# Square and row maximum of the last layer in one VectorE instruction, sums of the clipped softmax accumulated by its product, and new orders of steps

## The diff under test

The square moves from ScalarE into one VectorE instruction that multiplies `GS` by itself, writes `H` and keeps the row maximum of the products in `am1`. The product that masks the exponentials accumulates each row's sum, and the separate reduction goes; the reciprocal now waits for the product's semaphore as before. `max3` is no longer a step of ScalarE. The digits and letters of the orders of all engines are replaced.

```diff
-        (("in3", "TVS"), ("max3", "VSG"), ("round3", "S"), ("turn3", "TS"), ("out3", "TV"))]
+        (("in3", "TVS"), ("max3", "VG"), ("round3", "S"), ("turn3", "TS"), ("out3", "TV"))]
...
 TURNS_OF = {
-    "T": ("01012021012031031010103201231023020121320312302101320212313202102133020301321321030023212133130033"
-          "21223130312020313221233302013132"),
-    "V": ("01202120310313021300221103302110212032012132302013213003213213020313213030121230322033120212313303"
-          "12"),
-    "S": ("01201023101010013210320010212310021213130223201231202101323302030123032113001232213310320033312210"
-          "301130122120323232303123021230313132"),
-    "G": ("2223330100213101221023031232303011022132331203"),
+    "T": ("10012021012031020230311021012310203012102100321310132321032302212103230301231132303200212133133030"
+          "21212333020210313212323031201323"),
+    "V": ("01202120310312320321001100213301201210321230230211323003213213020313230131202313022013301212323312"
+          "03"),
+    "S": ("01201203120030110211300022101012012031130123202313201221230332030231013123023012132310323301320123"
+          "3012021231323021303210321323"),
+    "G": ("2223330120011301220230131232030311220332130231"),
 }
...
 HEAD_OF = {
-    "T": ("jjesjejvejsjeesevesjejjevseevsejejvvjsejjeseejvseevsevesejvejjsevesjeevseesevvesjejjjvvjjj"),
-    "V": ("tcwgoscumxcxctcocwpcgcucmcciscphcivwccsccccwccacnhcivcccscccccacinhvhv"),
-    "S": ("rqddldxdqrddvdqdclddvdddhvhxcrdddddvdddhdvdhcdddvdddddkdhvhvkhh"),
+    "T": ("jeseejjvseejsveejsejjvjjesjeevsejevjvsejjeseejvseveseesvjjevjesjeveseevsjeevjseevsejvjvjjj"),
+    "V": ("wtccoxgxccucmtsocpwcgciuccmcscphcivwcccsccccwcacnhicvcccsccccacicnhvhv"),
+    "S": ("rdddqlddvddxqrqdcldddvdxhvhdcdrdddcvddddhdvhdddddvkddhdvddhvkhh"),
 }
...
-                    link(dve.tensor_reduce(am1[:, w], GS[b], AX.X, ALU.max))
-                    link(dve.tensor_tensor(am1[:, w], am1[:, w], am1[:, w], ALU.mult))
+                    link(dve.tensor_tensor_reduce(out=H[b], in0=GS[b], in1=GS[b], scale=1.0, scalar=0.0, op0=ALU.mult,
+                                                  op1=ALU.max, accum_out=am1[:, w]))
...
                         last = dve.scalar_tensor_tensor(out=P3[b][:, j, :], in0=SC[b][:, j, :],
                                                         scalar=top3[:, b, j, 0:1], in1=EX3[b][:, j, :],
-                                                        op0=ALU.is_ge, op1=ALU.mult)
+                                                        op0=ALU.is_ge, op1=ALU.mult,
+                                                        accum_out=sum2[:, b, j:j + 1])
                     last.then_inc(s["s_p3"], 1)
-                    dve.wait_ge(s["s_p3"], nth("V", ["clip3"], step, b))
-                    link(dve.tensor_reduce(sum2[:, b], P3[b], AX.X, ALU.add))
+                    dve.wait_ge(s["s_p3"], nth("V", ["clip3"], "clip3", b))
                     link(dve.reciprocal(sum2[:, b], sum2[:, b]))
...
-                if step[0] == "max3":
-                    act.wait_ge(s["s_gs"], nth("S", INS, ("in3", step[1]), b))
-                    act.wait_ge(s["s_gv"], nth("V", IN3, ("in3", step[1]), b))
-                    act.activation(H[b], GS[b], ACT.Square).then_inc(s["s_sq"], 1)
                 if step in ROUNDS:
 
-                    if step[0] == "round3":
-                        act.wait_ge(s["s_sq"], nth("S", MAX3, ("max3", step[1]), b))
                     act.wait_ge(s["s_rh"], nth("V", FULL, ("in2b" if step[0] == "round2" else "max3", step[1]), b))
```

More of the change, by code:

```diff
@@ L79 @@
 HEAD_OF = {
-    "T": ("jjesjejvejsjeesevesjejjevseevsejejvvjsejjeseejvseevsevesejvejjsevesjeevseesevvesjejjjvvjjj"),
-    "V": ("tcwgoscumxcxctcocwpcgcucmcciscphcivwccsccccwccacnhcivcccscccccacinhvhv"),
-    "S": ("rqddldxqdrddvdqdclddvdddhvhxcrdddddvdddhdvdhcdddvdddddkdhvhvkhh"),
+    "T": ("jeseejjvseejsveejsejjvjjesjeevsejevjvsejjeseejvseveseesvjjevjesjeveseevsjeevjseevsejvjvjjj"),
+    "V": ("wtccoxgxccucmtsocpwcgciuccmcscphcivwcccsccccwcacnhicvcccsccccacicnhvhv"),
+    "S": ("rdddqlddvddxqrqdcldddvdxhvhdcdrdddcvddddhdvhdddddvkddhdvddhvkhh"),
 }
```

## What the kernel has to compute

```python
def _L3_xattn_ref(x, W_qkv, W_o, beta_q, beta_k, gate, log_tau, K_mem, V_mem, clip_k):   # clip_k = 54
    D = x.shape[-1]
    scale = D ** (-0.5)
    qkv = x @ W_qkv.T
    Q = qkv[..., :D]
    alpha = jax.nn.sigmoid(gate)
    tau = jnp.exp(log_tau)
    coef = (alpha * beta_q + (1.0 - alpha) * beta_k) * scale * tau
    scores = coef * jnp.einsum('bsd,bnd->bsn', Q, K_mem)
    scores = scores - jnp.max(scores, axis=-1, keepdims=True)
    thr = jax.lax.top_k(scores, clip_k)[0][..., -1:]
    scores = jnp.where(scores < thr, -jnp.inf, scores)
    att = jax.nn.softmax(scores, axis=-1)
    out = jnp.einsum('bsn,bnd->bsd', att, V_mem)
    return out @ W_o.T

def _L3_ffn_ref(x, w1, w2):                                  # w1: 1024 x 256, w2: 256 x 1024
    def _quant_act(x):
        scale = Q_MAX / jnp.clip(jnp.max(jnp.abs(x), axis=-1, keepdims=True), EPS)
        xq = jnp.clip(jnp.round(x * scale), -Q_MAX - 1.0, Q_MAX) / scale
        return x + jax.lax.stop_gradient(xq - x)
    def bitlinear(x, w):
        return jnp.einsum('bsi,oi->bso', _quant_act(x), _quant_weight(w))
    h = bitlinear(x, w1)
    h = jnp.square(jax.nn.relu(h))
    return bitlinear(h, w2)

x = x + jnp.tanh(g_xattn[3]) * _L3_xattn_ref(_layernorm(x), ..., ctx_2048, ctx_2048, 54)
x = x + jnp.tanh(g_ffn[3]) * _L3_ffn_ref(_layernorm(x), L3_ffn_w1, L3_ffn_w2)
```

## Baseline

| | |
|---|---|
| time, median of 3 | 523.45 us |
| profiled execution, own time | 522.26 us |
| its span | 520.5 us |
| TensorE busy | 445.3 us (86%) |
| VectorE busy | 353.7 us (68%) |
| ScalarE busy | 234.1 us (45%) |
| GpSimd busy | 138.7 us (27%) |
| TensorE clock granted, mean | 0.941 |
| chain that ended last | PE 59%, DVE 21%, ACT 9% of the span |

### One profiled run, no edit

One profiled execution on the slowest core, in us unless ns is written; L12 is line 12 of the kernel. 1 busy time (PEld: TensorE's weight loads), 2 busy tenths in 40 slices (PEclk: granted clock), 3 DMA queues, 4 the chain that ended last, 5 costly groups with the idle time before them and its releaser, 6 DMA issues.

```text
span 520.5 us, 7551 instructions
## 1 busy us (share of the span) xinstructions
PE 445.3 (86%) x2718; PEld 329.1 (63%) x2718; DVE 353.7 (68%) x952; ACT 234.1 (45%) x428; POOL 138.7 (27%) x151
## 2 busy tenths in 40 slices
PE   0899999998999997889999799999979786556675
PEld 0688877546878785446666478787747565435444
DVE  6564345845921398899786762576458999899983
ACT  1200000642214285446655123446768655434896
POOL 5100000005688771031545870021001100200100
PEclk9999996999999999758999799999989998977999
DMA  7797081002588644001000200000000000000001
GB/s 259 207 391 260 1 282 40 1 1 83 212 336 292 218 177 162 1 1 40 3 2 10 73 2 0 1 0 1 0 1 1 2 1 1 0 1 0 11 31 42
DMA packets 23272, 40.98 MB, mean 79 GB/s; under 512 B 4342, under 2 KB 17273, under 8 KB 23234
## 3 DMA queue, kind: packets, MB, share of 16 engines
q1 hardware_dynamic: 21698, 36.52, 20.1%
q0 software_dynamic: 1536, 3.96, 2.2%
HBM read 32.32 MB, written 8.39 MB: 78 GB/s over the span
## 4 chain that ended last, share of the span: by engine, by line
PE 59%; DVE 21%; ACT 9%; issue 4%; DMA 3%; POOL 2%; ACTq 0%; POOLq 0%; DVEq 0%; SPq 0%
PE bank L1591 6%; PE bank L1550 6%; PE bank L1560 5%; PE bank L1791 4%; PE bank L1924 3%; PE bank L1667 3%; PE bank L1975 3%; PE bank L1938 3%; DVE top L1204 2%; PE bank L2001 2%; PE bank L1960 2%; PE bank L1771 2%; DMA y_rows<-ph,yrow 2%; DVE big L1195 2%; ACT big L1499 2%
## 5 line engine op out<-in xcount | busy, mean ns | idle before, releaser
L500 POOL TENSOR_TENSOR rstd<-ve,neghalf 128x2 f32<-128x2 f32 x32 | 23.3, 730 | 186.6 <-DVE ve L666 186.6
L1230 ACT ACTIVATE HT<-bank 128x512 f32<-128x512 f32 x18 | 10.5, 594 | 51.3 <-PE bank L1532 51.3
L1667 PEld LDWEIGHTS bank<-ph,big 128*128 128x128 f32 x256 | 30.9, 192 | 1.9 <-ACT ph L1284 0.8
L1550 PE MATMUL bank<-HM,CT 128*128 128x256 f32 x128 | 30.0, 397 | 1.2 <-DVE HM L695 1.2
L1667 PE MATMUL bank<-ph,big 128*128 128x64 f32 x256 | 30.5, 272 | 0.4 <-ACT ph L1284 0.4
L1591 PE MATMUL bank<-HT,SH 128*128 128x512 f32 x64 | 30.9, 633 | 0.0
L1390 ACT ACTIVATE HM<-bank 128x512 f32<-128x512 f32 x32 | 19.0, 597 | 22.9 <-PE bank L1776 19.9
L602 POOL TENSOR_TENSOR ar<-ar,neghalf 128x32 f32<-128x32 f32 x4 | 22.0, 5499 | 26.4 <-DVE ar L986 26.4
L1550 PEld LDWEIGHTS bank<-HM,CT 128*128 128x128 f32 x128 | 25.6, 201 | 5.3 <-issue 1.5
L1532 PE MATMUL bank<-identf,HN 128*128 128x128 f32 x72 | 12.5, 311 | 18.3 <-DVE HN L671 18.3
L1560 PE MATMUL bank<-CT,WK 128*128 128x256 f32 x128 | 28.1, 379 | 0.0
(11 more groups left out here) (367 smaller groups left out, 1157.9 us busy)
## 6 DMA issues: line engine op xcount, KB each, us to landing
big<-in_ew SPq DMA_DIRECT2D x16, 768.0 KB, 6.7
y_rows<-zer SPq DMA_DIRECT2D x1, 4096.0 KB
WK<-y_rows SPq DMA_DIRECT2D x4, 512.0 KB, 3.7
ph<-y_rows SPq DMA_DIRECT2D x4, 512.0 KB, 4.7
X<-in_x SPq DMA_DIRECT2D x4, 256.0 KB, 6.3
CT<-in_ctxT SPq DMA_DIRECT2D x1, 1024.0 KB, 8.0
CN<-in_ctx SPq DMA_DIRECT2D x1, 1024.0 KB, 12.4
ar<-in_q2g SPq DMA_DIRECT2D x1, 1024.0 KB, 4.8
```

Source lines behind the costliest of these rows:

```text
L500: pool.tensor_tensor(rstd[:, b, :], ve[:, b, :], neghalf[:, 0:TB], ALU.pow)\
L1550: last = pe.matmul(bank_a(b)[:, S * m:S * (m + 1)], CT[:, k, S * e + P * m:S * e + P * (m + 1)], hm[b % 2][:, e, k, :], start=(e + k == 0) ...
L1667: last = pe.matmul(bank[2 + q][:, at + 64 * i:at + 64 * (i + 1)], w[:, k, P * i:P * (i + 1)], xgT[:, q, k, 64 * i:64 * (i + 1)], start=(k ...
```

## Measured

New time over old: 0.9878, so faster.

| | before | after |
|---|---|---|
| time, median | 523.83 us (4 runs, 522.9 to 526.18) | 515.96 us (4 runs, 513.28 to 518.67) |
| ratio | | 0.9878 (95% interval 0.9838 to 0.9917) |
| profiled execution: time, span | 522.26, 520.5 us | 518.67, 516.9 us |
| VectorE busy | 353.7 us | 347.1 us |
| ScalarE busy | 234.1 us | 225.0 us |

The kernel is faster by 1.2%, some 6.4 us by the ratio; the two medians of four runs are 7.9 us apart. The profiled execution of after was the longest of its four, so its span is only 3.6 us shorter.

A forecast was written before the change was run, and what follows sets the result against it. VectorE was taken to bind first in the clips, VectorE and ScalarE both to be full from 480 to 505 us. The sum was 523.45 - 2.4 (reductions) - 4.2 (squares) = 516.8 us, range 510 to 523.5.

The forecast's parts named there:

- VectorE is full in the clips: 400 to 440 us, in the clip passes: VectorE binds first, busy 38.2 of 40 us, ScalarE 25.6 us.
- the sums there are worth 2.4 us: Clipped softmax: four VectorE reductions of 0.69 us go, 2.8 us in all, less 0.4 us for accumulating, leaving 2.4 us.
- The 50 ns that were allowed for each product that also sums: Masking products of 482 ns: accumulating was allowed 50 ns more each, 0.4 us for eight.
- Nearly all on the path: The 2.4 us from the removed reductions, in VectorE's full stretch ahead of the last layer, would nearly all shorten the kernel.
- the fused instruction costs about 1.3 us: Last layer, VectorE: square and row maximum in one instruction over 1024 columns, about 1.3 us, leaving VectorE about even.
- The way to a slower kernel, two passes at 2.4 us: Last layer: fused instruction at 2.4 us, eight times on full VectorE, about 526 us; slower by over 1% had 0.09.
- the last layer gives back 4.2 of 8.5 us of squares: Last layer: eight ScalarE squares of 1.06 us go, 8.5 us in all; 4.2 us expected back.
- VectorE is as full as ScalarE until 505 us: 480 to 505 us: both engines full, 22.3 and 22.2 of 25 us, hence 4.2 us back and not 8.5.
- some 6 us: Behind VectorE's last reciprocal, 10 us from the end: round, turn, copy and output need some 6 us in a row.
- the new orders count as zero, with 3 us either way: Ahead of 400 us: the new orders move no work and count as zero, with 3 us either way.
- the 6.6 of the two terms: Whole kernel: 6.6 us saved, from 2.4 us for the removed reductions and 4.2 us for the squares.

## Afterwards

### Why the prediction was right, and which of its steps missed

The change took the median from 523.83 to 515.96 us, 1.2% by the ratio of the runs, where 516.8 was forecast. The main cause is that ScalarE lost one square of 1.06 us for each of eight tiles in the last layer, where its queue sets the pace: that stage, from the last clip's masking product to the end, fell from 42.9 to 37.9 us, and the part of it in which ScalarE was busy without a break (25.7 of 26 us before) shrank to 18 us. With a spare square of 1.05 us for each tile given back to ScalarE, for which the rounding waits, and VectorE's work unchanged, the stage took 44.1 us and the whole kernel 523.3 us, against 523.88 us for the kernel before beside it. The second cause is the sum of the clipped softmax taken out of VectorE's full queue: with the reductions alone put back, the clips took 1.7 us more and the last layer 0.5 us more, 2.2 us together. From 250 us on the kernel got 5.8 us shorter: these 2.2 us, 4.5 us more in the last layer and 1.5 us more in the clips, less 2.4 us that the new orders lose ahead of the clips.

- **That VectorE is full in the clips, and that the sums there are worth 2.4 us.** The size held in the new orders: with the reductions put back, clips and last layer took 2.2 us more. The 50 ns that were allowed for each product that also sums did not show: from the first product to the reciprocal a clip took 1.63 us with the reduction and 0.93 us without. "Nearly all on the path" held only there. With the new instructions in the old orders the clips shrank from 65.3 to 64.8 us, though three reductions, 2.1 us, had gone from them: VectorE's waits for TensorE and ScalarE at two places of that order grew from 2.1 to 3.7 us.
- **That the fused instruction costs about 1.3 us.** It took 1.22 us and 0.08 us for the read of the accumulator behind it. The forecast came from the slope of other rows (1.03 ns a column). The way to a slower kernel, two passes at 2.4 us, did not come about. The Trainium skill ("Vector Engine (DVE) Microarchitecture Reference", section "Points that are easy to get wrong") warns that a scalar-tensor-tensor instruction with two SBUF sources that are not bf16 runs at half rate. Here the masking product reads two fp32 tiles of 256 columns and takes 482 ns, accumulating or not, where twice 1.03 ns a column would alone be 527 ns; and the fused instruction, of another kind but also with two fp32 reads, takes 1.22 us for 1024 columns, where it would be 2.1 us. The measurement decides: neither was halved.
- **That the last layer gives back 4.2 of 8.5 us of squares.** The size was near, and it needed the new orders: the last layer gave 5.0 us, of which 0.5 us are the last clip's sum, so 4.5 us for the squares; in the old orders squares and that sum together gave 3.4 us. Put back on the changed kernel, right ahead of the rounding, the square cost 5.5 us, some 1.1 us of it by an estimate because the rounding then waits for it. The reason given for halving the term was wrong in part: that VectorE is as full as ScalarE until 505 us, so that what comes back lies in the drain at the end. From the last masking product to VectorE's last reciprocal the time fell from 32.9 to 29.6 us, 3.3 of the 5.0; only 1.7 came behind it. With the spare square on ScalarE and VectorE's work unchanged, that part was back at 33.2 us. So VectorE, busy 22.3 of 25 us there, was still held up by ScalarE: with the spare square its waits in the last layer came to 11.3 us in all, without it to 4.7. The "some 6 us" that the prediction set against the 10 us behind the last reciprocal were too few as well: with the squares gone, rounding, transposes, copies and output still took 8.3 us, 2.6 of them behind VectorE's last addition to x.
- **That the new orders count as zero, with 3 us either way.** Within the bounds, but not zero, and not one number. They lose 2.4 us between 250 us and the clips (160.4 to 162.8 us, in every kernel that has them 162.7 to 163.2). With the old instructions they are a loss of 2.6 us from 250 us on, in a trace whose last layer had a granted TensorE clock of 0.92 instead of 1.00, so that a part of it may be the clock's; with the new ones they are a gain of 1.8 us (264.6 to 262.8). This gain made up for what the new instructions could not deliver in the old orders: there they gave 4.0 us, not the 6.6 of the two terms. So the sum of 6.6 us came out near the measured 6.4 partly by luck: terms that were each off compensated.

What stays open is which swap of steps costs the 2.4 us ahead of the clips; no kernel was run that changes the orders of that stretch alone. Of the 1.5 us that the clips gave beyond their sums, 1.0 us is seen as shorter waits of VectorE for TensorE and ScalarE (2.1 to 1.1 us); the rest stays open too.

### What to carry to other kernels

When two engines are both nearly full in a stage, work that moves from one into a pass that the other makes anyway can be worth more than the drain at the end: here 3.3 of 5.0 us came ahead of it. The engine that looks as full may be waiting for the other, and a spare instruction given back to one of them tells which. Fixed orders and the durations they were laid out for belong together: here the new instructions in the old orders gave 4.0 us from 250 us on, the new orders with the old instructions lost 2.6, and both together gave 5.8. So change them together, and price neither alone. To compare traces whose beginnings scatter by several microseconds, measure between instructions that all versions share; here that told 2 us apart where six runs of the whole kernel, 511.83 to 524.48 us, could not.

### What the hardware showed beyond that

- An instruction that also accumulates shows as two in the trace, the main one and an accumulator read of 80 to 86 ns. In the last clip the read starts 0.07 us ahead of the recorded end of its product and together with the next instruction, and two products with reads took the time of two without within 0.02 us: the next instruction starts 0.93 us behind the first product with reads and 0.91 us behind it without.
- The same kernel reached the first squaring of the heads of the second block at 247.5 and at 254.1 us in two executions, with all stretches behind it equal within 0.2 us. In the one that came there late VectorE waited 5.5 us for the gathered rows of the first block, in the other 0.5 us. The granted TensorE clock of the 35 to 42 us ahead of that squaring differed too, from 0.73 to 0.90 in the traces of kernels with the same orders. Such a share is a mixture of the two levels: in the trace with 0.73 it was 1.00 (2.4 GHz) from 225 to 233 us and 0.50 (1.2 GHz) from 241 to 253 us.
